# h of the later blocks made by channels from statistics rows that are read back, with centred gate weights

### Which function is being tuned?

```python
# wkv: a recurrence over 128 steps for each of 16 sequences and 256 channels, k = layernorm(x), v = ctx
x = x + tanh(g_xattn[0]) * wkv(time_decay, time_first, layernorm(x), ctx)      # x1
# mixture of 16 experts of 176 features, the 6 best weigh in
h = layernorm(x).reshape(T, 256)             # (x - mean) / sqrt(var + 1e-5)
logits = h @ gate_w.T
scores = softmax(logits); cw = the 6 largest scores, 0 elsewhere
for e in range(16):
    y += cw[:, e:e+1] * ((silu(h @ w_gate[e].T) * (h @ w_up[e].T)) @ w_down[e].T)
x = x + tanh(g_ffn[0]) * y
```

### What does the change do?

For the later blocks h is no longer made by tokens and turned back. VectorE takes the statistics in the same step in which x1 is turned; GpSimd makes 1/deviation and -mean/deviation; TensorE turns these (eight columns) in one transpose, ScalarE copies them out and stores them to memory as two rows of 512, and reads them back broadcast to all partitions into the buffer of v. VectorE makes h from x1 by channels, a product and a sum for each half of the channels. The logits are made from x1 with gate weights from which their mean over the channels was subtracted once in the head, and are scaled by 1/deviation when the largest is subtracted. In the first block, the second spreading matmul of each pair moves between the next step's gate and up matmuls, into another bank, and VectorE waits for one spreading matmul at a time; three weight tiles are split later, and some parts of the preparation change their step. The kernel's offsets of k move from VectorE to GpSimd.

```diff
-SPLITS = {... 13: 15, 14: 17, 15: 20, 16: 22, ...}
+SPLITS = {... 13: 19, 14: 20, 15: 21, 16: 22, ...}
 BESIDE = {
-    "x1_0": (23, 12), "x1_1": (24, 13), "turn_x1": (25, 14), "h_statistics": (26, 15), "h_normalise": (27, 16),
-    "turn_h": (28, 17), "logits": (29, 18), "route": (30, 19), "turn_cw": (31, 20),
+    "x1_0": (23, 12), "x1_1": (24, 13), "turn_x1": (25, 14), "h_statistics": (25, 14), "logits": (26, 15),
+    "h_rows_out": (27, 16), "route": (27, 16), "h_rows_in": (28, 17), "turn_cw": (29, 18), "h_make_0": (30, 19),
+    "h_make_1": (30, 20),
 }
...
         def spread_of(n):
-            return ps_mix[:, 1, n % 2 * (TOK // 2):(n % 2 + 1) * (TOK // 2)]
+            return ps_mix[:, 1 - n % 2, 0:TOK // 2]
...
             def logits(u):      # TensorE
                 if u < 2:
+                    pe.wait_ge(gate_centred.sem, 1)
                     pe.wait_ge(h_lo_ready.sem, h_lo_ready.at(u))
+                else:
+                    pe.wait_ge(h_bn.sem, h_bn.at(u))
+                rows = chan(b_h) if u < 2 else chan(x_of(b))
...
+            def turn_norm():
+                return nc.tensor.transpose(ps_mix[0:2 * RUNS, 0, 0:P], norm[:, :, :].rearrange("p k n -> p (k n)"), ident[:, :])
...
                 by_h(n, ps_gate[:, n % 2, 0:w], 0).then_inc(gate_done.sem, 1)
+                if n in (2, LEAD + 2):
+                    spread_cw(n - 1)
...
                 if n == 1:
                     turn_cw(0)
                     spread_cw(0)
-                    spread_cw(1)
...
                 if n == LEAD:
                     turn_cw(1)
                     spread_cw(LEAD)
-                    spread_cw(LEAD + 1)
...
-                if due("turn_h", n):
-                    turn_h(due("turn_h", n))
                 if due("logits", n):
                     logits(due("logits", n))
+                if due("h_rows_out", n):
+                    u = due("h_rows_out", n)
+                    pe.wait_ge(h_mrs.sem, h_mrs.at(u))
+                    pe.wait_ge(lsub_ready.sem, lsub_ready.at(u))
+                    turn_norm().then_inc(h_norm_turned.sem, 1)
...
+            pe.wait_ge(half_ready.sem, 1)
+            pe.wait_ge(consts_in.sem, 16)
+            for c in range(CC):
+                mm = nc.tensor.matmul(ps_gate[:, 0, 0:EXPERTS], minus_half[:, 0:1].to_broadcast([P, P]), gw[:, c, :],
+                                      start=(c == 0), stop=(c == CC - 1))
+            mm.then_inc(gate_sums.sem, 1)
...
-            def whole_h(u):     # ScalarE
...
+            def store_h_rows(u):
+                act.wait_ge(h_norm_turned.sem, h_norm_turned.at(u))
+                nc.scalar.copy(norm_rows, ps_mix[0:2 * RUNS, 0, 0:P]).then_inc(h_norm_kept.sem, 1)
+                act.wait_ge(h_norm_kept.sem, h_norm_kept.at(u))
+                act.dma_start(h_rows[UNITS[u][0]].rearrange("(r t) -> r t", t=STEPS), norm_rows
+                              ).then_inc(h_rows_stored.sem, 16)
+            def read_h_rows(u):
...
+                act.wait_ge(h_rows_stored.sem, h_rows_stored.at(u))
+                act.dma_start(v_a[:, :], h_rows[b:b + 1, :].broadcast_to([P, 2 * TOK])).then_inc(h_rows_read.sem, 16)
...
-                if due("h_normalise", n):
-                    normalise(due("h_normalise", n), tokm(e1_h), ps_tok, h_mrs, h_norm)
...
             def split_h(u):
                 act.wait_ge(up_done.sem, FIRST[u])
-                act.wait_ge(h_ready.sem, h_ready.at(u))
                 for c in range(CC):
+                    act.wait_ge(h_made.sem, h_made.at(u, c + 1))
                     nc.scalar.copy(h_hi[:, c, :], chan(b_h)[:, c, :]).then_inc(h_hi_ready.sem, 1)
...
+            def make_h(u, c):   # VectorE
...
+                nc.vector.tensor_tensor(chan(b_h)[:, c, :], chan(x_of(b))[:, c, :], h_scale,
+                                        ALU.mult).then_inc(h_scaled.sem, 1)
+                dve.wait_ge(h_scaled.sem, h_scaled.at(u, c + 1))
+                nc.vector.tensor_tensor(chan(b_h)[:, c, :], chan(b_h)[:, c, :], h_offset,
+                                        ALU.add).then_inc(h_made.sem, 1)
...
-                    dve.wait_ge(cw_spread.sem, 4 * SPREAD[n] + (n - FIRST[SPREAD[n]]) // 2 * 2 + 2)
+                    dve.wait_ge(cw_spread.sem, sum(i <= n for i in SPREAD))
...
             nc.vector.tensor_scalar(minus_u[:, :], time_first, -1.0, 0.0, ALU.mult, ALU.min).then_inc(u_ready.sem, 1)
+            dve.wait_ge(gate_sums.sem, 1)
+            for c in range(CC):
+                last = nc.vector.scalar_tensor_tensor(gw[:, c, :], ps_gate[:, 0, 0:EXPERTS], 2.0 / CH, gw[:, c, :],
+                                                      ALU.mult, ALU.add)
+            last.then_inc(gate_centred.sem, 1)
             k_statistics(0)
```

More of the change, by code:

```diff
@@ L67 @@
 SPREAD = {**{n: 0 for n in range(4)}, LEAD: 1, LEAD + 1: 1}
-SPLITS = {7: 2, 8: 5, 9: 7, 10: 9, 11: 10, 12: 12, 13: 15, 14: 17, 15: 20, 16: 22, 17: 23, 18: 24, 19: 25, 20: 26, 21: 27}
+SPLITS = {7: 2, 8: 5, 9: 7, 10: 9, 11: 10, 12: 12, 13: 19, 14: 20, 15: 21, 16: 22, 17: 23, 18: 24, 19: 25, 20: 26, 21: 27}
 SPLIT_AT = {n: j for j, n in SPLITS.items()}
 BESIDE = {
-    "load_k": (1, 0), "load_v": (3, 0), "k_statistics": (10, 1), "k_offsets": (11, 2), "k_normalise_0": (11, 2),
[5 rows of a table removed]
-    "turn_h": (28, 17), "logits": (29, 18), "route": (30, 19), "turn_cw": (31, 20),
+    "load_k": (1, 0), "load_v": (3, 0), "k_statistics": (10, 1), "k_normalise_0": (11, 2),
[6 rows of a table added]
+    "h_rows_out": (27, 16), "route": (27, 16), "h_rows_in": (28, 17), "turn_cw": (29, 18), "h_make_0": (30, 19),
+    "h_make_1": (30, 20),
 }
@@ L93 @@
 LATER_DMA = (0, 0) + (16,) * (BLOCKS - 1)
+LATER_C = (0, 0) + (CC,) * (BLOCKS - 1)
 def owners(j):
@@ L152, in program @@
     cw_rows = nc.dram_tensor("cw_rows", (BLOCKS, EXPERTS, TOK), F32, kind="Internal").ap()
+    h_rows = nc.dram_tensor("h_rows", (BLOCKS, 2 * TOK), F32, kind="Internal").ap()
     with ExitStack() as ctx:
@@ L191, in program @@
         var_eps = sb("var_eps", [P, RUNS])
-        rs = sb("rs", [P, RUNS])
-        minus_mrs = sb("minus_mrs", [P, RUNS])
+        norm = sb("norm", [P, 2, RUNS])
+        rs, minus_mrs = norm[:, 0, :], norm[:, 1, :]
+        minus_mean = sb("minus_mean", [P, RUNS])
         lmax = sb("lmax", [P, RUNS])
@@ L231, in x_of @@
             return x_x1[b % 2]
+        norm_rows = e2_cw[0:2 * RUNS, TOK:TOK + STEPS]
+        h_scale, h_offset = chan(v_a)[:, 0, :], chan(v_a)[:, 1, :]
         xk = tokm(xk_den)
@@ L279, in program @@
         k_mrs, k_norm = signal("k_mrs", LATER), signal("k_norm", BY_SEQ)
+        k_mean, h_mean = signal("k_mean", LATER), signal("h_mean", LATER)
         k_turned, e1_ready, e2_ready = signal("k_turned"), signal("e1_ready", BY_C), signal("e2_ready", BY_C)
@@ L286, in program @@
         x1_turned, h_bn, h_mv, h_eps = signal("x1_turned", BY_SEQ), signal("h_bn"), signal("h_mv"), signal("h_eps")
-        h_rs, h_mrs, h_norm = signal("h_rs"), signal("h_mrs", LATER), signal("h_norm", BY_SEQ)
-        h_turned, h_ready, logits_ready = signal("h_turned", BY_SEQ), signal("h_ready", BY_SEQ), signal("logits_ready")
+        h_rs, h_mrs, h_norm = signal("h_rs"), signal("h_mrs", LATER), signal("h_norm", BY_SEQ[:2])
+        h_turned, h_ready, logits_ready = signal("h_turned", BY_SEQ[:2]), signal("h_ready", BY_SEQ[:2]), signal("logits_ready")
         lmax_ready, lsub_ready = signal("lmax_ready"), signal("lsub_ready")
@@ L297, in program @@
         first_hi_ready = signal("first_hi_ready")
+        gate_sums, gate_centred = signal("gate_sums"), signal("gate_centred")
+        h_rows_stored, h_rows_read = signal("h_rows_stored", LATER_DMA), signal("h_rows_read", LATER_DMA)
+        h_scaled, h_made = signal("h_scaled", LATER_C), signal("h_made", LATER_C)
+        h_norm_turned, h_norm_kept = signal("h_norm_turned", LATER), signal("h_norm_kept", LATER)
         gate_done, up_done, down_done = signal("gate_done"), signal("up_done"), signal("down_done")
@@ L433, in logits @@
             def logits(u):
+                b = UNITS[u][0]
                 if u < 2:
+                    pe.wait_ge(gate_centred.sem, 1)
                     pe.wait_ge(h_lo_ready.sem, h_lo_ready.at(u))
+                else:
+                    pe.wait_ge(h_bn.sem, h_bn.at(u))
+                rows = chan(b_h) if u < 2 else chan(x_of(b))
                 for i in range(runs_of(u)):
                     n = seq0(u) + i
-                    pe.wait_ge(h_ready.sem, h_ready.at(u, bank_mates(u, i)))
+                    if u < 2:
+                        pe.wait_ge(h_ready.sem, h_ready.at(u, bank_mates(u, i)))
                     for c in range(CC):
                         mm = nc.tensor.matmul(ps_mix[:, 0, i * EXPERTS:(i + 1) * EXPERTS],
-                                              chan(b_h)[:, c, n * P:(n + 1) * P], gw[:, c, :],
+                                              rows[:, c, n * P:(n + 1) * P], gw[:, c, :],
```

(59 more changed lines are left out.)

### Where does the old version spend its time?

How to read it: one execution, slowest core, us unless ns; L and a number is a source line. 1 busy time by engine, 2 the same in 40 slices (tenths; PEclk the granted TensorE clock), 3 DMA queues, 4 the chain that set the end, 5 groups by cost and what they waited for, 6 DMA issues and landing times.

```text
span 418.4 us, 5845 instructions
## 1 busy us (share of the span) xinstructions
PE 397.0 (95%) x1990; PEld 334.3 (80%) x1990; DVE 244.8 (59%) x487; ACT 183.7 (44%) x326; POOL 201.0 (48%) x170
## 2 busy tenths in 40 slices
PE   1689989799999999999999999999999999999996
PEld 0579988688888888888888888888888888888884
DVE  5888555699535535997535636995535523333332
ACT  5564657654546247233545257132445332232321
POOL 4896666889842234844423334744323232333322
PEclk9999999999999999999999999999999999999999
DMA  7537242345120722222112623122112321212211
GB/s 239 175 118 199 93 124 93 114 150 189 62 65 10 208 88 86 91 77 75 53 51 78 193 71 106 60 76 75 52 51 73 108 76 52 76 54 73 64 61 52
DMA packets 22446, 39.86 MB, mean 95 GB/s; under 512 B 3392, under 2 KB 6496, under 8 KB 22416
## 3 DMA queue, kind: packets, MB, share of 16 engines
q1 hardware_dynamic: 17104, 28.47, 21.7%
q10 hardware_dynamic: 5312, 11.01, 8.4%
HBM read 37.24 MB, written 2.23 MB: 94 GB/s over the span
## 4 chain that ended last, share of the span: by engine, by line
PE 82%; DVE 6%; POOL 4%; ACT 4%; issue 3%; DMA 1%; ACTq 0%; DVEq 0%; POOLq 0%
PE ps_gate L380 9%; PE ps_y L384 9%; PE ps_y L380 9%; PE ps_y L381 9%; PE ps_gate L381 9%; PE ps_gate L384 9%; PE ps_up L380 8%; PE ps_up L381 8%; PE ps_up L384 8%; PE ps_mix L440 1%; POOL a_lo L841 1%; POOL w_lo L802 1%; DMA xk_den<-x_tok 1%; PE ps_mix L401 1%; DVE bn L903 1%
## 5 line engine op out<-in xcount | busy, mean ns | idle before, releaser
L841 POOL TENSOR_TENSOR a_lo<-a,a_hi 128x512 fp32r<-128x512 f32 (+1 forms) x98 | 126.4, 1290 | 201.8 <-ACT a_hi L727 201.6
L1093 DVE TENSOR_TENSOR ps_up<-a,ps_up 128x512 f32<-128x512 f32 (+1 forms) x92 | 59.9, 651 | 134.9 <-PE ps_up L384 103.3
L727 ACT CAST a_hi<-a 128x512 fp32r<-128x512 f32 (+1 forms) x98 | 56.7, 578 | 175.0 <-DVE a L1096 168.5
L380 PE MATMUL ps_gate<-h_hi,w_hi 128*128 128x512 f32 (+1 forms) x196 | 73.3, 379 | 1.2 <-ACT a L714 0.8
L380 PE MATMUL ps_up<-h_hi,w_hi 128*128 128x512 f32 (+1 forms) x196 | 71.6, 370 | 1.6 <-DVE a L1096 1.6
L380 PE MATMUL ps_y<-a_hi,w_hi 128*128 128x512 f32 (+1 forms) x196 | 71.3, 368 | 0.0
L381 PE MATMUL ps_gate<-h_hi,w_lo 128*128 128x512 f32 (+1 forms) x196 | 71.3, 368 | 0.0
L381 PE MATMUL ps_up<-h_hi,w_lo 128*128 128x512 f32 (+1 forms) x196 | 71.1, 367 | 0.0
L381 PE MATMUL ps_y<-a_hi,w_lo 128*128 128x512 f32 (+1 forms) x196 | 71.1, 367 | 0.0
L714 ACT ACTIVATE a<-ps_gate 128x512 f32<-128x512 f32 (+1 forms) x98 | 54.1, 553 | 34.5 <-PE ps_gate L384 32.7
L1096 DVE TENSOR_TENSOR a<-ps_up,cw_b 128x512 f32<-128x512 f32 (+1 forms) x92 | 59.9, 651 | 7.5 <-DMA cw_b<-cw_rows 4.5
(11 more groups left out here) (108 smaller groups left out, 388.4 us busy)
## 6 DMA issues: line engine op xcount, KB each, us to landing
cw_b<-cw_rows SPq DMA_DIRECT2D x29, 256.0 KB, 3.1
w_raw<-w_all ACTq DMA_DIRECT2D x12, 384.0 KB, 3.9
w_raw<-w_all SPq DMA_DIRECT2D x10, 384.0 KB, 3.2
cw_b<-cw_rows SPq DMA_DIRECT2D x14, 224.0 KB, 2.8
cw_b<-cw_rows SPq DMA_DIRECT2D x14, 192.0 KB, 3.1
cw_b<-cw_rows SPq DMA_DIRECT2D x14, 160.0 KB, 2.5
cw_b<-cw_rows SPq DMA_DIRECT2D x17, 128.0 KB, 2.9
out<-x_x SPq DMA_DIRECT2D x8, 256.0 KB, 3.8
```

Source lines behind the costliest of these rows:

```text
L380: nc.tensor.matmul(dst, w[0], m_hi, start=start, stop=False)
L727: nc.scalar.copy(a_hi[:, n % 2, 0:w], a32[:, n % 2, 0:w]).then_inc(a_hi_ready.sem, 1)
L841: nc.gpsimd.tensor_tensor(a_lo[:, n % 2, 0:w], a32[:, n % 2, 0:w], a_hi[:, n % 2, 0:w].bitcast(F32), ALU.subtract).then_inc(a_lo_ready.sem, 1)
L1093: nc.vector.tensor_tensor(up, a, up, ALU.mult).then_inc(gu_ready.sem, 1)
```

### How long did it take before?

| | before |
|---|---|
| median of 3 runs | 420.49 us (419.91 to 422.15) |
| profiled execution | 420.31 us, span 418.4 us |
| PE (TensorE matmul) busy | 397.0 us, 95% |
| DVE (VectorE) busy | 244.8 us, 59% |
| POOL (GpSimd) busy | 201.0 us, 48% |
| ACT (ScalarE) busy | 183.7 us, 44% |
| granted TensorE clock | 1.00 |

### Did it help?

The edit saved 1.5% of the run time.

| | before | after |
|---|---|---|
| median | 420.46 us (419.91 to 422.15) | 414.77 us (414.76 to 414.85) |
| ratio | | 0.9845 (95%: 0.9811 to 0.988); the quotient of the two medians is 0.9865 |
| span of the profiled execution | 418.4 us | 413.0 us |
| PE busy | 397.0 us | 395.1 us |
| DVE busy | 244.8 us | 255.3 us |

A forecast was written before the change was run, and what follows sets the result against it. TensorE, busy 95% of the span, was taken to bound the kernel. Turns 2.1 us plus spreading waits 1.2 us less centring 0.2 us gave 3.1 us, so 417.4 us, between 415.9 and 419.1.

The forecast's parts named there:

- The turns: Later blocks' h: eight turns removed cost 0.80 us, one added some 0.10 us; 3 x 0.70 = 2.1 us saved on TensorE.
- The new work of VectorE and the read-back: Per later block, four VectorE passes of 128x512, a stored row and a broadcast read hide in about two 3.9 us tiles.
- the feared wait for h: Strongest opposing case: TensorE waits some 1.5 us for h at three block starts, about 422 us; slower had chance 0.05.
- The spreading matmuls: First block, two waits before the spreading matmuls: VectorE's chain starts some 0.6 us earlier at each, 1.2 us gained.
- The centring of the gate weights: Centring the gate weights ahead of the first statistics costs about 0.2 us in the head.
- the 1.6 us wait on VectorE's product: First block: this TensorE wait moves along when VectorE's chain starts earlier, so nothing was counted for it.

### Why was the prediction right in direction and too small?

- **The main cause.** The kernel is 5.7 us faster for two reasons. In the first block TensorE starts step 26 3.27 us earlier than before, because other engines hold it up less: some of their work changed its step. The largest single move puts GpSimd's weighings and VectorE's first denominator into other steps; with these alone put back the kernel took 2.0 us more. From step 26 to the last step TensorE gains another 2.08 us, because the eight turns of h per later block are gone. The forecast had 1.0 us for the first part (1.2 us less 0.2 us) and 2.1 us for the second. The second part is read from the step times; no run had the new way of making h alone.
- **The turns.** The prediction priced the removed turns at 0.80 us and the added one at 0.10 us per block, 0.70 us a block and 2.1 us in all. Measured were 0.49 us in the first of the three preparations and 0.80 and 0.79 us in the other two, 2.08 us together. The mechanism is right, and the total agrees because two misses cancel. Eight turns also lengthen the step behind them (4.18 us against 4.08 us for a plain one), which the price left out. And the first preparation gave 0.27 us back, which is the next point.
- **The new work of VectorE and the read-back.** The prediction said that they hide in two tiles (of 3.9 us; a plain step takes 4.08 us). In two of the three preparations they do: the broadcast read lands within 3.7 to 4.8 us, and the first steps of blocks 2 and 3 take 4.08 us as before. At the start of block 1, for which both halves of h are made in one step, the low part of h comes late, TensorE's weight load waits 0.35 us for it, and the step takes 4.35 us in place of 4.08 us. So the feared wait for h came at one block start out of three, with 0.27 us and not 1.5 us.
- **The spreading matmuls.** Forecast were 1.2 us for the two gaps in which TensorE waited for ScalarE's copy of the turned weights. With the old spreading put back alone the kernel took 416.41 us, 1.6 us more than 414.77 us. The mechanism is right. At the two gaps it brought 0.5 and 0.7 us; the 0.4 us that were missed come in step 7, in which TensorE takes 2.66 us instead of 3.06 us.
- **The centring of the gate weights.** Forecast was a loss of 0.2 us in the head. The first turn of k starts at 7.06 us and not at 6.96 us, but in two kernels without centring it starts at 7.05 and 7.10 us, so no loss shows there. Step 0 starts no later than before (22.65 and 22.73 us), but takes 2.67 to 2.69 us in the changed kernel and the four built on it, against 2.51 us in the kernel before. That 0.2 us fits the forecast's size, but no run took the centring alone, so its cause is not shown.
- **The step that failed.** The prediction gave "nothing for the 1.6 us wait on VectorE's product, which moves along". It did not move along: the change takes it away. The kernel before, in step 19:

  ```profile
  75.93 0.69 DVE L992 TENSOR_TENSOR xk_den<-b_h,e_cw 128x508 f32<-128x508 f32 x1 [2.54 <-ACT e_cw L605]
  76.54 0.42 DVE L1093 TENSOR_TENSOR ps_up<-a,ps_up 128x256 f32<-128x256 f32 x1
  76.99 0.42 DVE L1096 TENSOR_TENSOR a<-ps_up,cw_b 128x256 f32<-128x256 f32 x1
  77.47 0.39 PE L380 MATMUL ps_up<-h_hi,w_hi 128*128 128x256 f32 x1 [1.56 <-DVE a L1096]
  ```

  VectorE's queue had the denominator (`xk_den`) ahead of the products of a tile; it waited 2.54 us for ScalarE's table load and exponentials, and TensorE's up matmul stood behind for 1.56 us. The change moves `denominator_0` from step 16 to 17, behind those products, and GpSimd's `weigh_0` and `weigh_1` from 16 and 17 to 15 and 16, `weigh_new_0` and `weigh_new_1` from 18 and 19 to 17 and 18 (the cut diff does not show these). With the weighings and this denominator back in their old steps, and nothing else, the wait of 1.56 us was back and the kernel took 416.80 us, 2.0 us more. I had read the wait from a list of totals and put it down to the spreading's chain, without looking at where it stands and at what VectorE did before.
- **Terms that were missing.** The sum had no term for two other moves. (a) Three weight tiles are split later. With the old split steps the kernel took 416.08 us, 1.3 us more: GpSimd's 1.84 us pass for the weight tile then stood ahead of the low part of a, and TensorE waited for that part five times, 2.9 us in all and up to 0.95 us, against twice and 0.9 us. (b) The offsets of k are made by GpSimd. With VectorE making them again the kernel took 415.57 us, 0.8 us more: its pass over four elements took 1.80 us beside a GpSimd pass, and ScalarE's normalising waited for it.
- **The parts do not add up.** Put back one at a time the four moves cost 1.6, 1.3, 2.0 and 0.8 us, 5.8 us in all before rounding, where the first block gains 3.3 us by step 26. The other way round, the kernel before with the later splits alone took 421.48 us, no faster than 420.84 us. What is saved up to step 21 can be limited by when x1 is ready for its turn in step 25, and that depends on how VectorE's last passes fall beside GpSimd's: with the splits alone, two of them took 2.26 us each where they had taken 1.00 and 1.85 us, and TensorE waited 1.57 us. The changed kernel still waits 0.83 us there; with the old splits it doesn't wait, which is why a loss of 2.4 us at step 21 ends as 1.3 us.
- **Cross-check of the two halves.** The kernel before with all the first block's moves, but h and the offsets of k as before, took 418.11 us, 2.7 us less than 420.84 us. The remaining 3.3 us to 414.77 us are the 2.1 us of the turns and the 0.8 us of the offsets, with 0.4 us left. In its profile that kernel also loses 0.63 us in step 46, where it waits 0.41 us for x1, because one VectorE pass took 1.88 us in place of 0.75 us beside a GpSimd pass (rows in the last section).

### What carries over to other kernels?

When TensorE is bound, list its waits with their times and look, for each, at what the releasing engine did just before: an instruction that waits for a third engine and stands ahead of the product in an in-order queue is worth moving behind it. Price a move by the wait that it takes away and then by the next deadline of the same stretch, here x1; a single move that saves 1.1 us may give all of it back there, and several together may keep it. A small pass of VectorE with two SBUF inputs cost nearly the length of the GpSimd pass that it met (1.81 us beside 1.85 us), so it is better put on GpSimd itself, or at another time.

### What did the runs show of the hardware that I had not expected?

- **VectorE waits out a whole GpSimd pass.** The profile of the kernel before, VectorE's and GpSimd's timeline:

```profile
58.26 1.85 POOL L802 TENSOR_TENSOR w_lo<-w_raw,w_hi 128x768 fp32r<-128x768 f32 x1
58.32 1.81 DVE L928 SCALAR_TENSOR_TENSOR minus_mrs<-mv,rs 128x4 f32<-128x4 f32 x1 [0.71 <-POOL rs L810]
```

  The same instruction's median is 0.153 us over six. It starts 0.06 us behind GpSimd's and ends 0.02 us after it (60.13 and 60.11 us). The Trainium skill, SBUF — State Buffer, section "Who interferes with whom", says that a VectorE instruction with two SBUF inputs contends with a GpSimd instruction that reads SBUF, and that the later one is blocked and not slowed; this trace agrees with 1.81 us. VectorE's products with one input in PSUM took 0.68 us in the changed kernel at 95.32 us, with a GpSimd pass of 1.75 us around them: not held up.

- **With nearly the same starts, once one engine was held up and once the other.** In a later block the kernel before ran this:

```profile
193.33 0.75 DVE L1027 SCALAR_TENSOR_TENSOR x_x<-num_y,g_tanh,x_x 128x512 f32<-128x512 f32 x1
193.38 1.84 POOL L841 TENSOR_TENSOR a_lo<-a,a_hi 128x512 fp32r<-128x512 f32 x1 [2.62 <-ACT a_hi L727]
```

  and the kernel with only the first block's moves this:

```profile
193.37 1.88 DVE L1027 SCALAR_TENSOR_TENSOR x_x<-num_y,g_tanh,x_x 128x512 f32<-128x512 f32 x1
193.41 1.29 POOL L841 TENSOR_TENSOR a_lo<-a,a_hi 128x512 fp32r<-128x512 f32 x1 [2.61 <-ACT a_hi L727]
...
195.30 0.66 PE L419 MATMUL ps_mix<-ident,x_x 128*128 128x128 f32 x4 [0.41 <-DVE x_x L1027]
```

  VectorE's record starts 0.05 us ahead of GpSimd's in the first and 0.04 us in the second. In the first GpSimd's pass is the long one, in the second VectorE's, and TensorE's step is 0.63 us longer. What decides is not shown by the starts in the profile.

- **Small float32 matmuls are dear.** The eight matmuls of 16 columns for the logits are recorded as 16 and take 1.85 us; eight turns of 128 columns take 1.03 us. The step with the logits takes 1.82 us more than a plain one (5.90 - 4.08), more than twice what the removed turns cost.

- **ScalarE's table load takes 1.28 us each time**, and a pair of them stands around the exponentials in the first block. The Trainium skill, ScalarE: Activation LUTs, section "What ACT_TABLE_LOAD costs", gives about 1283 ns; the trace agrees.
